# First cross attention of a decoder: key maxima on two 64-row halves of TensorE, value products in two halves

**Trace summary.** How to read it: one execution, slowest core, us unless ns; L and a number is a source line. 1 busy time by engine, 2 the same in 40 slices (tenths; PEclk the granted TensorE clock), 3 DMA queues, 4 the chain that set the end, 5 groups by cost and what they waited for, 6 DMA issues and landing times.

```text
span 1025.5 us, 16449 instructions
## 1 busy us (share of the span) xinstructions
PE 934.7 (91%) x5558; PEld 556.4 (54%) x5558; DVE 692.4 (68%) x1083; ACT 589.8 (58%) x1165; POOL 411.5 (40%) x263
## 2 busy tenths in 40 slices
PE   6789999997799999999887978999999999998776
PEld 3345555552255555555444535776776777765444
DVE  3799889986977887775036626857857857842352
ACT  3577868764477777778745754454454454443354
POOL 3697657643101111100010110775775775764000
PEclk9899999996699999999998995999999999999998
DMA  2467687847365544541030002110100110000000
GB/s 68 156 232 271 221 275 233 311 158 221 78 193 134 141 110 117 133 101 46 2 99 1 1 1 61 57 30 32 55 29 32 55 29 7 23 1 0 1 1 17
DMA packets 54006, 95.67 MB, mean 93 GB/s; under 512 B 12001, under 2 KB 36481, under 8 KB 53810
## 3 DMA queue, kind: packets, MB, share of 16 engines
q1 hardware_dynamic: 48002, 71.79, 24.2%
q10 hardware_dynamic: 5936, 23.00, 6.2%
HBM read 78.01 MB, written 16.68 MB: 92 GB/s over the span
## 4 chain that ended last, share of the span: by engine, by line
PE 60%; DVE 7%; ACT 6%; issue 4%; POOL 2%; DMA 1%; POOLq 0%; ACTq 0%; DVEq 0%
PE ps L1469 11%; PE ps L1492 10%; PE ps L871 8%; PE ps L898 7%; PE ps L840 6%; PE ps L1436 4%; PE ps L931 3%; DVE arena L1016 2%; PE ps L1238 2%; ACT arena L1335 2%; PE ps L1449 2%; POOL arena L1581 1%; PE ps L1510 1%; DVE arena L1284 1%; PE ps L880 1%
## 5 line engine op out<-in xcount | busy, mean ns | idle before, releaser
L1581 POOL TENSOR_TENSOR arena<-arena 128x800 f32<-128x800 f32 x96 | 184.8, 1925 | 113.2 <-ACT arena L1553 112.4
L957 ACT ACTIVATE arena<-ps 128x400 f32<-128x400 f32 (+1 forms) x384 | 167.2, 503 | 60.0 <-PE ps L898 57.1
L996 DVE TENSOR_REDUCE arena<-ps 128x1 f32<-128x512 f32 (+3 forms) x273 | 162.2, 652 | 39.5 <-PE ps L840 36.4
L1553 ACT ACTIVATE arena<-arena 128x400 f32<-128x400 f32 x192 | 101.0, 536 | 133.6 <-DVE arena L1615 133.4
L1615 DVE TENSOR_TENSOR arena<-ps,arena 128x400 f32<-128x400 f32 x192 | 106.4, 568 | 88.5 <-PE ps L1492 88.5
L1469 PE MATMUL ps<-arena 128*128 128x400 f32 (+1 forms) x384 | 150.6, 501 | 0.4 <-issue 0.4
L582 POOL TENSOR_TENSOR arena<-arena 128x800 f32<-128x800 f32 x63 | 118.2, 1893 | 37.8 <-DVE arena L692 20.0
L840 PE MATMUL ps<-arena 128*128 128x512 bf16 (+3 forms) x312 | 122.6, 403 | 7.2 <-DVE arena L969 3.2
L692 DVE TENSOR_TENSOR_SCAN arena<-ps,arena 128x400 f32<-128x400 f32 x128 | 119.6, 977 | 11.6 <-ACT ps L448 5.1
L898 PE MATMUL ps<-arena 97*128 97x200 bf16 (+1 forms) x768 | 116.9, 251 | 0.0
L313 PE MATMUL ps<-arena,weights_mamba 128*128 128x400 f32 x256 | 96.3, 499 | 0.0
(11 more groups left out here) (211 smaller groups left out, 1332.8 us busy)
## 6 DMA issues: line engine op xcount, KB each, us to landing
arena<-b_rows SPq DMA_DIRECT2D x64, 400.0 KB, 4.2
arena<-k_parts SPq DMA_DIRECT2D x48, 192.0 KB, 4.0
k_parts<-arena ACTq DMA_DIRECT2D x8, 1083.0 KB, 6.9
arena<-k_parts SPq DMA_DIRECT2D x48, 169.0 KB, 3.5
v_rows<-arena ACTq DMA_DIRECT2D x8, 816.0 KB, 10.8
arena<-v_rows SPq DMA_DIRECT2D x8, 816.0 KB, 6.5
ctxT<-ctx_t ACTq DMA_DIRECT2D x8, 722.0 KB, 9.6
ctxT<-ctx_t SPq DMA_DIRECT2D x8, 722.0 KB, 4.2
```

Of the source, the lines that this page charges most:

```text
L957: nc.scalar.activation(PT[kt % 2][0:n, g * HT:(g + 1) * HT], PS[0:n, QK_BANKS[g], 0:HT], ACT.Exp).then_inc(exp_done, 1)
L996: nc.vector.tensor_reduce(MX[0:m, t, c:c + 1], PS[0:m, max_bank(unit), 0:KC[c][1]], X_AXIS, ALU.max).then_inc(mx_read, 1)
L1581: nc.gpsimd.tensor_tensor(DS[0:n, :], PT5[kt % 2][0:n, :], (ZERO if kt == 0 else DS)[0:n, :], ALU.add).then_inc(ds5, 1)
```

**Timings so far.**

| what | value |
|---|---|
| median of 3 runs (lowest to highest) | 1030.12 us (1027.02 to 1030.46) |
| the profiled execution: its time, its span | 1027.33 us, 1025.5 us |
| TensorE matmul busy over the span | 934.7 us (91%) |
| VectorE busy | 692.4 us (68%) |
| ScalarE busy | 589.8 us (58%) |
| share of the ending chain on L898 (scores), L871 (values), L840 (maxima) | 7%, 8%, 6% |

**Computes.**

```python
# q: (8, 100, 128), k, v: (8, 1444, 128), 16 heads of 8 channels each
s = einsum('bhqd,bhkd->bhqk', heads(q), heads(k)) / sqrt(8)
out = einsum('bhqk,bhkd->bhqd', softmax(s), heads(v))
y = merge(out) @ Wo + bo
```

**Modification.** The masked queries are kept so that head `h` and head `h + 8` have the same columns but different rows: rows 0 to 63 hold the first eight heads, rows 64 to 127 the others. A maximum is then a matmul over 64 rows, and two of them, one in each half of the rows and into two banks, are issued one behind the other, behind score units 0 and 2 of a key tile, in place of one behind each of the four. The last 32 columns of each half (6 tiles and a quarter) share one tile over all 128 rows. From key tile 2 on, the value products of the first four head pairs go behind score unit 1 and the others behind score unit 3, in place of all behind unit 2. The queries of a batch are fetched in 24 transfers in place of 12, and one small copy puts the second half's last maxima into a column of its own.

```diff
+        HALF_TILES = 8 * L // 128
+        HALF_LAST = 8 * L - 128 * HALF_TILES
+        QM = [b16(8 * L + 2 * HALF_LAST) for _ in range(2)]
+        HALF_COLS = 128 * (HALF_TILES + 1)
+        QS = [b16(2 * HALF_COLS) for _ in range(2)]
...
+        def query_columns(p):
+            at = p // 4 * HALF_COLS + p % 4 * 2 * L
+            return slice(at, at + 2 * L)
...
-        def pe_max(unit, u, b, first=False):
-
-
-            t, c = unit // 3, unit % 3
-            at, n = KC[c]
-            m = 128 if t < TILES - 1 else TLAST
+        def max_place(unit, first):
+
+            if first:
+                t, c = unit // 3, unit % 3
+                h = None if t == HALF_TILES else int(t > HALF_TILES)
+                return h, t % (HALF_TILES + 1), c, t
+            if unit >= 6 * HALF_TILES:
+                return None, 0, unit - 6 * HALF_TILES, HALF_TILES
+            h, t, c = unit % 2, unit // 6, unit // 2 % 3
+            return h, t, c, t if h == 0 else HALF_TILES + 1 + t
+
+        def max_rows(unit, first):
+            return 128 if max_place(unit, first)[0] is not None else 2 * HALF_LAST
+
+        def pe_max_waits(unit, u, b, first=False):
             if unit == 0:
                 nc.tensor.wait_ge(kh_ld[u], loads_until(b, u, 16))
-                nc.tensor.wait_ge(qm_ready, b + 1)
+                nc.tensor.wait_ge(qm_ready, 2 * b + 2)
             if first:
                 pe_first_maxima(unit, mx_read)
             else:
@@ -836,13 +852,30 @@
                     nc.tensor.wait_ge(job_free, max(2 * b - 2, 1))
                 if unit == DEN_SLOT + 2 and b >= 2:
                     nc.tensor.wait_ge(job_free, 2 * b - 1)
+
+        def pe_max(unit, u, first=False):
+            h, t, c, _ = max_place(unit, first)
+            at, n = KC[c]
             bank = FIRST_BANKS[unit % 5] if first else max_bank(unit)
-            nc.tensor.matmul(PS[0:m, bank, 0:n], QM[u][:, t * 128:t * 128 + m], KH[u][:, at:at + n], start=True, stop=True).then_inc(mx_mm, 1)
+            if h is None:
+                m = nc.tensor.matmul(PS[0:2 * HALF_LAST, bank, 0:n], QM[u][:, 8 * L:8 * L + 2 * HALF_LAST], KH[u][:, at:at + n], start=True, stop=True)
+            else:
+                m = nc.tensor.matmul(PS[:, bank, 0:n], QM[u][64 * h:64 * h + 64, t * 128:t * 128 + 128], KH[u][64 * h:64 * h + 64, at:at + n], start=True, stop=True)
+            m.then_inc(mx_mm, 1)
+
+        def pe_max_pair(unit, u, b):
+
+            units = range(unit, min(unit + 2, MAXU))
+            for i in units:
+                pe_max_waits(i, u, b)
+            for i in units:
+                pe_max(i, u)
+            return len(units)
...
-            for unit in range(EARLY):
-                pe_max(unit, 1, 1)
+            for unit in range(0, EARLY, 2):
+                pe_max_pair(unit, 1, 1)
...
                             p = 2 * g + i
-                            m = nc.tensor.matmul(PS[0:n, QK_BANKS[g], i * 2 * L:(i + 1) * 2 * L], KST[u][0:97, p, kt * 128:kt * 128 + n], QS[u][0:97, p * 2 * L:(p + 1) * 2 * L],
+                            m = nc.tensor.matmul(PS[0:n, QK_BANKS[g], i * 2 * L:(i + 1) * 2 * L], KST[u][0:97, p, kt * 128:kt * 128 + n], QS[u][0:97, query_columns(p)],
                                                  start=(i == 0), stop=True, skip_group_check=True)
                         m.then_inc(unit_done, 1)
-                        if more and nxt < MAXU:
-                            pe_max(nxt, 1 - u, b + 1)
-                            nxt += 1
-                        if more == 2 and kt > M_AT + 1 and early < EARLY:
-                            pe_max(early, u, b + 2)
-                            early += 1
+                        if more and g % 2 == 0 and nxt < MAXU:
+                            nxt += pe_max_pair(nxt, 1 - u, b + 1)
+                        if more == 2 and g % 2 == 0 and kt > M_AT + 1 and early < EARLY:
+                            early += pe_max_pair(early, u, b + 2)
                         if b > 0 and kt == 1 and g == 1:
                             denominators(b - 1)
-                        if g == 2:
-                            for r in range(2):
+                        for r in range(2):
+                            if g == (2 if kt < 2 else 2 * r + 1):
                                 if kt > 0:
                                     pv(b, u, kt - 1, r)
                                 elif b > 0:
...
-            engine.tensor_tensor(QM[u].rearrange("p (h n) -> p h n", h=16), QP[0][:, bass.ds(b * L, L)].unsqueeze(1).broadcast_to([128, 16, L]),
-                                 wts["of_head"][:, :].unsqueeze(2).broadcast_to([128, 16, L]), ALU.mult).then_inc(qm_ready, 1)
+            engine.tensor_tensor(QM[u][:, 0:8 * L].rearrange("p (h n) -> p h n", h=8), QP[0][:, bass.ds(b * L, L)].unsqueeze(1).broadcast_to([128, 8, L]),
+                                 wts["of_half"][:, :].unsqueeze(2).broadcast_to([128, 8, L]), ALU.mult).then_inc(qm_ready, 1)
+            engine.tensor_tensor(QM[u][:, 8 * L:].rearrange("p (h n) -> p h n", h=2), QP[0][:, (b + 1) * L - HALF_LAST:(b + 1) * L].unsqueeze(1).broadcast_to([128, 2, HALF_LAST]),
+                                 wts["of_head"][:, 7:16:8].unsqueeze(2).broadcast_to([128, 2, HALF_LAST]), ALU.mult).then_inc(qm_ready, 1)
...
-                nc.vector.tensor_reduce(MXC, MX, X_AXIS, ALU.max, negate=True).then_inc(mxc_ready, 1)
+                nc.vector.tensor_reduce(MXC[:, 0:TILES], MX, X_AXIS, ALU.max, negate=True).then_inc(mxc_ready, 1)
+                nc.vector.tensor_reduce(MXC[0:HALF_LAST, TILES:TILES + 1], MX[HALF_LAST:2 * HALF_LAST, HALF_TILES, :], X_AXIS, ALU.max, negate=True).then_inc(mxc_ready, 1)
...
-            nc.vector.sem_inc(mxc_ready, 1)
+            nc.vector.tensor_copy(MXC[0:HALF_LAST, TILES:TILES + 1], MXC[HALF_LAST:2 * HALF_LAST, HALF_TILES:HALF_TILES + 1]).then_inc(mxc_ready, 2)
...
-                    nc.sync.dma_start(dst[r0:r0 + 8 * NT:NT, 0:16 * L].rearrange("d (p s q) -> d p s q", p=8, s=2)[:, :, s, :],
-                                      a["q_parts"][pq].rearrange("(p s d) n -> s d p n", s=2, d=8)[s][:, :, bass.ds(b * L, L)]).then_inc(done, 16)
+                    for h in range(2):
+                        nc.sync.dma_start(dst[r0:r0 + 8 * NT:NT, h * HALF_COLS:h * HALF_COLS + 8 * L].rearrange("d (p s q) -> d p s q", p=4, s=2)[:, :, s, :],
+                                          a["q_parts"][pq].rearrange("(h p s d) n -> h s d p n", h=2, s=2, d=8)[h, s][:, :, bass.ds(b * L, L)]).then_inc(done, 16)
```

More of the change, by code:

```diff
@@ L727, in build @@
         PT = [f32(16 * L) for _ in range(2)]
-        QM = [b16(16 * L) for _ in range(2)]
-        QS = [b16(13 * 128) for _ in range(2)]
+        HALF_TILES = 8 * L // 128
[3 more added lines that the diff above has]
+        QS = [b16(2 * HALF_COLS) for _ in range(2)]
         ONE_ROW = b16(S)
@@ L737, in build @@
         AS, RD = f32(HT), f32(HT)
-        TILES = -(-16 * L // 128)
-        TLAST = 16 * L - 128 * (TILES - 1)
-        MX, MXC = f32(TILES * 3).rearrange("p (t c) -> p t c", c=3), f32(TILES)
+        TILES = 2 * HALF_TILES + 1
+        MX, MXC = f32(TILES * 3).rearrange("p (t c) -> p t c", c=3), f32(TILES + 1)
         MB = b16(128)
@@ L745, in build @@
         DH0 = 8.0 ** -0.5
-        QDMA = 16 * 2 * len(TERMS)
+        QDMA = 16 * 4 * len(TERMS)
         NT = len(TERMS)
@@ L838, in pe_max @@
                     nc.tensor.wait_ge(job_free, 2 * b - 1)
+        def pe_max(unit, u, first=False):
+            h, t, c, _ = max_place(unit, first)
+            at, n = KC[c]
             bank = FIRST_BANKS[unit % 5] if first else max_bank(unit)
-            nc.tensor.matmul(PS[0:m, bank, 0:n], QM[u][:, t * 128:t * 128 + m], KH[u][:, at:at + n], start=True, stop=True).then_inc(mx_mm, 1)
+            if h is None:
[10 more added lines that the diff above has]
+            return len(units)
         def pe_mt(b):
-            nc.tensor.wait_ge(mxc_ready, b + 1)
-            nc.tensor.transpose(PS[0:TILES, TURNED_BANK, 0:128], MXC, wts["ident"][:, :]).then_inc(mt_mm, 1)
+            nc.tensor.wait_ge(mxc_ready, 2 * b + 2)
+            nc.tensor.transpose(PS[0:TILES + 1, TURNED_BANK, 0:128], MXC, wts["ident"][:, :]).then_inc(mt_mm, 1)
         def pe_xattn0():
@@ L856, in pe_xattn0 @@
             for unit in range(MAXU):
-                pe_max(unit, 0, 0, True)
+                pe_max_waits(unit, 0, 0, True)
+                pe_max(unit, 0, True)
             pe_mt(0)
@@ L938, in act_xattn0 @@
             for unit in range(MAXU):
-                act_half(unit, FIRST_BANKS[unit % 5], tile_rows(unit), KC[unit % 3][1], mx_mm, mx_read, HALVES, half_ready)
+                act_half(unit, FIRST_BANKS[unit % 5], max_rows(unit, True), KC[unit % 3][1], mx_mm, mx_read, HALVES, half_ready)
             nc.scalar.wait_ge(mt_mm, 1)
-            nc.scalar.activation(MB[0:TILES, :], PS[0:TILES, TURNED_BANK, 0:128], ACT.Copy).then_inc(job_free, 1)
```

(18 more changed lines are left out.)

**Forecast.** TensorE was taken to set the pace, VectorE close behind. 9 us added over the key tiles, less some 2.7 us of TensorE's idle time and about 1 us of masking, gave 1035 us, range 1020 to 1049 us.

**Outcome.** The kernel now needs 2.2% more time.

The changed kernel takes 1052.28 us (median of 4 runs, 1043.33 to 1055.51), against 1030.29 us for the kernel before in the same rounds: a ratio of 1.0216, 95% interval 1.0173 to 1.0258. It is slower by 22 us; the prediction had 5 us and a range that ended at 1049 us.

The account below looks back on a forecast made before the run.

Parts of the forecast that it names:

- The saving on the maxima: In a key tile: two units run side by side save two units of maxima, about 0.40 us.
- The 24 transfers: Query fetches of a batch: they have a whole batch to land and should cost nothing.
- VectorE stands close behind TensorE: Where maxima are made: VectorE needs 2.42 us a key tile, TensorE about 2.45, so cheaper maxima win only a few hundredths.
- VectorE's idle time outside key tiles 8 and 9: In a batch: VectorE's idle time was said to lie in key tiles 8 and 9 (3.94 us), reducing gaplessly where maxima are made.
- 0.33 us of returns: In a key tile: three more returns to the whole array, 0.11 us more each, add 0.33 us.
- an estimated 0.2 us for entering: In a key tile: entering a division of the array three more times adds an estimated 0.2 us.
- The net: In a key tile: 0.53 us added against 0.40 saved, or 0.13 us more.
- ten key tiles of seven batches: Where the added time acts: 0.13 us more in each key tile, 9 us in all.
- TensorE's idle time: In a batch: 0.39 us of TensorE's idle time takes back some of the loss, some 2.7 us in all.
- The halved masking of the first queries: In the first batch: halved masking of the queries takes back about 1 us.

**Why the prediction missed the size.**

The forecast was "slightly slower, 1035 us"; the kernel takes 1052.28 us, 22 us more than before. The direction and its reason held: more changes between a divided and the whole array cost more than the cheaper maxima give back. The steps that failed are terms of the sum. The saving on the maxima was set too high (0.25 us in a key tile, not 0.40), so that a key tile loses 0.2 us and not 0.13. The 24 transfers were set at nothing and cost 6.3 us by themselves. The sum had no term for the last batch (1.5 us more with the values in halves) and nothing of its own for the first (4.6 us more).

**The main cause is the value products in two halves**, eight matmuls behind score unit 1 and eight behind unit 3 in place of sixteen behind unit 2. With that alone put into the kernel before, it took 1044.0 us in place of 1028.96, a ratio of 1.0140 (1.0120 to 1.0160). The reason is visible in the chain of waits: the values run in columns of the array, the scores on the whole of it, and the scores behind a divided stretch take 0.28 us in place of 0.17. In halves, the values bring that return twice and take 0.47 us twice in place of 0.80 once: 0.24 us more in a key tile. In the last batch, which makes no maxima, the halves alone make 21.38 us of 19.86, and with one block in the changed kernel it is 19.86 again. In the batches with maxima one block is no cure: there the pairs of maxima, two units issued together in place of one at a time, cost about as much without the halves, as the first point below says. The Trainium skill says in "TensorEngine Tiling (Array Packing)", section "Tiling Modes", that changing the tiling mode drains the engine. The 0.11 us of each return fits that.

- *VectorE stands close behind TensorE, so cheaper maxima can win little.* This held, and more sharply than said. With the values back in one block the changed kernel still took 1045.26 us, because pairs of maxima in three banks make VectorE and TensorE wait for each other: 2.8 us for a key tile. The Trainium skill, "TensorEngine Tiling (Array Packing)", section "Performance Considerations", warns that tiling speeds TensorE up but not the emptying of PSUM. Here VectorE's 2.42 us for the four units of a key tile lie close under the 2.46 us that the tile took before. One reading was too strong: VectorE's idle time outside key tiles 8 and 9 is not nothing, as four gaps of 0.19 to 0.71 us, 1.85 us together, lie in the tiles around the start of a batch.
- *A key tile saves 0.40 us on the maxima, two units of four.* It saves 0.25 us, 0.61 in place of 0.86: two in row halves take 0.31 us together on the average, not the 0.22 of one. Two units at the 0.22 to 0.26 us that the prediction read would be 0.44 to 0.52 us already, not 0.40.
- *A key tile adds 0.33 us of returns and an estimated 0.2 us for entering.* The returns measured 0.33 us (1.12 us for the scores in place of 0.79). Beyond them the values take 0.13 us more in two halves than in one block; whether that is the entering was not shown, and for the pairs it cannot be told from their own 0.31. The net is 0.2 us in place of 0.13.
- *This acts in ten key tiles of seven batches.* It did not act evenly. Of the 1.34 us that a middle batch without late keys is longer (31.49 in place of 30.15), 0.79 lie in the four key tiles from the values of tile 2 to those of tile 6, and 0.46 in two tiles without maxima, from the values of tile 7 to those of tile 9. The halves of the values act in the eighth batch too: the last two batches are 3.6 us longer together.
- *TensorE's idle time gives 0.39 us a batch back.* It did not: of 30 us TensorE is idle for 0.70 after (29.30 busy) and was for 0.39 before. What did come back lies in the other key tiles, most of them around the start of a batch, where the kernel before had waited for ScalarE and VectorE already: together they are only 0.09 us longer.
- *The 24 transfers have a whole batch to land and should cost nothing.* This was the wrong question. Their issue holds SyncE's queue for 17 us in place of 8.4, and the keys of the next maxima stand behind them. With the 24 transfers alone the kernel before took 1035.28 us in place of 1028.96, ratio 1.0061 (1.0029 to 1.0092), and TensorE waited for the keys in six batches. In the changed kernel's trace it waited in two, which took 32.93 and 31.96 us in place of 31.49. With the keys fetched ahead of the queries these waits are gone. The Trainium skill, "DMA: Bandwidth & Descriptors", section "Issuing engines are not separate DMA queues", calls the issuing time usually small relative to the transfer. At 0.70 us each, 24 of them in a row are not small here, and the measurement decides.
- *The halved masking of the first queries gives 1 us back.* It took longer: one operation of 1.83 us became two of 0.99 and 1.63, which end 2.54 us after the first began. The second has 64 columns; the same operation took 0.29 us on GpSimd later.
- *Nothing of its own was foreseen for the rest of the first batch*, which lost 4.6 us from its first reduction on (44.0 us in place of 39.4). The halves alone made it 41.4, the 24 transfers alone 41.3; with maxima over all rows in the new places it is 43.1. TensorE's clock stays at its lower level until about 287 us in place of 275. That is 13 us after the first reduction; before it was 3 us, with the halves alone 5, with the transfers alone and with maxima over all rows 7. Longer first batches go roughly with a later rise, but no run changed the clock alone. Issuing the first eight maxima singly brought back 0.4 us only, with the rise still 13 us after the first reduction. So how the loss divides between halves, late keys, pairs and clock is open.

The single parts do not add up to the whole: halves 15.0 us and transfers 6.3 us make 21.3, near the 22 measured, while the changed kernel without the halves still loses 16. In the profiled executions this attention alone lost 17.0 us with the whole change and 15.5 with the halves alone; the rest of the 22 lies ahead of it (1.7) and behind it (3.6, in the same instructions). Likely reasons are that longer batches give the transfers more time, and that the halves take away the pairs' waits while they add their own. What the pairs cost without the halves and without the 24 transfers was not tried.

**What to carry to other kernels.**

Count the changes between divisions of the array in an inner loop before the matmuls that run side by side: here two became eight in a key tile, each return to the whole array cost 0.11 us, and a pair of 64-row matmuls of 512 columns spared just that (0.32 us in place of 0.43). Keep work of one division together, unless an engine behind it starves. And where a queue issues in order, price the issue of many small transfers (0.70 us each here) against what stands behind them, not only when they land.

**What the runs showed of the hardware that was not expected.**

Two matmuls of 512 columns in different 64-row halves take 0.32 us in the chain, against 0.43 us for two over 128 rows: a factor of 1.3, not 2. Nothing is left of it once the next matmuls on the whole array are counted, 0.28 us in place of 0.17: the sum is 0.60 us either way.

A VectorE product of 128x64 took 1.63 us in the first batch's masking, ahead of 0.29 us for the same one on GpSimd. It ended within 0.1 us of a GpSimd product that ran beside it from 244.41 to 246.76 us:

```profile
244.30 0.99 DVE L1001 TENSOR_TENSOR arena<-arena,weights_mamba 128x800 bf16<-128x800 bf16 x1 [0.60 <-ACT arena L969]
245.21 1.63 DVE L1003 TENSOR_TENSOR arena<-arena,weights_mamba 128x64 bf16<-128x64 bf16 x1
```

```profile
244.41 2.35 POOL L1009 TENSOR_TENSOR arena<-arena 128x800 f32<-128x800 f32 x1 [24.77 <-ACT arena L969]
```

All four traces with this masking show 1.62 to 1.63 us and an end within 0.1 us of GpSimd's. The GpSimd product in turn ended 1.45 to 1.47 us after VectorE's first product, whether that took 0.99 us or, before the change, 1.83. That each waited for the other is likely from the times, and was not tried.

The stretch behind the attention, with the same instructions in every kernel, took 515.9 to 521.5 us. Differences of 3 to 5 us between single executions of this program mean little; the lengths of batches without late transfers, which repeat to some hundredths, are the better measure.
